# A two-layer mixture-of-experts kernel: 128 stationary columns in small down blocks, one branch around the overflow loop, and down products block by block

### Which function is being tuned?

```python
def _L0_ffn_ref(hidden_states, ln_weight, router_weight, gate_up_proj, down_proj, shared_gate_w, shared_up_w, shared_down_w):
    x = _rmsnorm(hidden_states, ln_weight).reshape(-1, H)
    logits = x @ router_weight
    probs = jax.nn.softmax(logits, axis=-1)
    top_vals, top_idx = jax.lax.top_k(probs, TOP_K)
    aff = jnp.zeros((T, E), x.dtype).at[jnp.arange(T)[:, None], top_idx].set(top_vals)
    gu = jnp.einsum('th,ehi->eti', x, gate_up_proj)
    gate, up = jnp.split(gu, 2, axis=-1)
    h = jax.nn.silu(gate) * up
    expert_out = jnp.einsum('eti,eih->eth', h, down_proj)
    routed = jnp.einsum('te,eth->th', aff, expert_out)
    sh = jax.nn.silu(x @ shared_gate_w) * (x @ shared_up_w)
    shared = sh @ shared_down_w
    return (routed + shared).reshape(B, S, H)
```

### Which lines change?

There are three parts. A block of at most 64 rows keeps 128 columns of the stationary operand, where these still lie within the tensor; the surplus rows of the PSUM bank are not read. That holds for the third block of the windows of 304, 288 and 272 rows, and not for that of 320. The down products of a window run block by block and not step by step with the blocks inside. All engines have one branch around the overflow loop (shown for DVE; SyncE, GpSimd, ScalarE and TensorE have the same).

```diff
+            def down_full(to, par, kk, b0, n):
+
+                flat = hT_f.bitcast(F16)
+                n0 = 4 * CH + kk * C
+                for hh, wh in ((0, 0), (0, 1), (1, 0)):
+                    h0 = (kk * 2 + hh) * n + b0
+                    last = pe.matmul(to[:, :], flat[:, h0:h0 + P], wbuf[:, par, wh, n0:n0 + C],
+                                     start=(kk == 0 and hh == 0 and wh == 0), stop=(kk == KD - 1 and hh == 1))
+                return last
+
...
-                for kk in range(KD):
-                    if kk % 4 == 0:
-                        converted(w, 4 + kk // 4)
-                    pe.wait_ge(s_hlo, unit0[w] + (kk // 2 + 1 if per == 1 else kk + 1))
-                    for b, (b0, m) in enumerate(blocks[w]):
-                        last = down_k(bank[4 + b], par, kk, b0, m, n)
-                        if kk == KD - 1:
-                            last.then_inc(s_down, 1)
-                    if w + 1 == NSW and kk in (3, 5, 7) and (kk - 3) // 2 < len(blocks[NSW]):
-                        rows_T(NSW, (kk - 3) // 2)
+                for b, (b0, m) in enumerate(blocks[w]):
+                    for kk in range(KD):
+                        if b == 0 and kk % 4 == 0:
+                            converted(w, 4 + kk // 4)
+                        if b == 0:
+                            pe.wait_ge(s_hlo, unit0[w] + (kk // 2 + 1 if per == 1 else kk + 1))
+                        if m <= P // 2 and (2 * KD - 1) * n + b0 + P <= 2 * 2560:
+                            last = down_full(bank[4 + b], par, kk, b0, n)
+                        else:
+                            last = down_k(bank[4 + b], par, kk, b0, m, n)
+                        if w + 1 == NSW and b == 1 and kk in (1, 3, 5) and kk // 2 < len(blocks[NSW]):
+                            rows_T(NSW, kk // 2)
+                    last.then_inc(s_down, 1)
...
             nov = dve.value_load(ntile[0:1, 0:1], min_val=0, max_val=MAXOV)
-            with dve.Fori(0, MAXOV) as t:
-                with dve.If(t < nov):
...
-                dve.end_ifs()
+            with dve.If(nov > 0):
+                with dve.Fori(0, MAXOV) as t:
+                    with dve.If(t < nov):
...
+                    dve.end_ifs()
+            dve.end_ifs()
```

More of the change, by code:

```diff
@@ L503, in _ @@
             nov = sp.value_load(ntile[0:1, 0:1], min_val=0, max_val=MAXOV)
[L504 to L512, removed]
+            with sp.If(nov > 0):
+                with sp.Fori(0, MAXOV) as t:
+                    with sp.If(t < nov):
+                        rk = sp.value_load(tab[0:1, bass.ds(t, 1)], min_val=0, max_val=E0 - 1)
+                        e = sp.value_load(ordi[0:1, bass.ds(rk, 1)], min_val=0, max_val=E0 - 1)
+                        sp.wait_ge(s_vend, t + 1)
+                        sp.dma_start(xs[:, 0, :].bitcast(I32), xs_dram[bass.ds(t * P + OVB, P), :]).then_inc(s_xsl[0], 16)
+                        for c in range(NPC):
+                            load_chunk(vst[:, c, :], s_vw, e, c)
+                    sp.end_ifs()
+            sp.end_ifs()
             for m in range(E1 + 1):
@@ L613, in _ @@
             nov = pool.value_load(ntile[0:1, 0:1], min_val=0, max_val=MAXOV)
[L614 to L623, removed]
+            with pool.If(nov > 0):
+                with pool.Fori(0, MAXOV) as t:
+                    with pool.If(t < nov):
+                        pool.wait_ge(s_slot, t + (ROUTED + 1))
+                        pool.wait_ge(s_osb, t + (ROUTED + 1))
+                        pool.sem_inc(s_adding, 1)
+                        pool.indirect_dma_start(acc_dram, bass.IndirectOffsetOnAxis(slot[:, 0, 0:1], 0), osb[:, 0, :], None,
+                                                compute_op=ALU.add).then_inc(s_ost, 16)
+                        pool.wait_ge(s_ost, t * 16 + (16 * ROUTED + 16))
+                        pool.sem_inc(s_vend, 1)
+                    pool.end_ifs()
+            pool.end_ifs()
             link(pool.memset(mhalf[:, :], -0.5))
@@ L840, in _ @@
             nov = act.value_load(ntile[0:1, 0:1], min_val=0, max_val=MAXOV)
[L841 to L859, removed]
@@ new lines, in _ @@
+            with act.If(nov > 0):
+                with act.Fori(0, MAXOV) as t:
+                    with act.If(t < nov):
+                        act.wait_ge(s_vend, t + 1)
+                        act.wait_ge(s_vw, t * 160 + 160)
+                        for c in range(NPC):
+                            act.activation(wbuf[:, 1, 0, c * CH:(c + 1) * CH], vst[:, c, :], ACT.Copy, scale=WSCALE)\
+                                .then_inc(s_hi, 1)
+                        act.wait_ge(s_xtr, t + (BLOCKS + 1))
+                        act.copy(xT(0, P), bank[7][:, :].bitcast(F16).rearrange("p (k n) -> p k n", n=P)).then_inc(s_xTs, 1)
+                        for q in range(4):
+                            act.wait_ge(s_gu, t * 8 + (2 * UNITS + 2 * q + 1))
+                            if q >= 2:
+                                act.wait_ge(s_h, t * 4 + (UNITS + q - 1))
+                            act.activation(sil[:, q % 2, 0:2 * P], bank[2 * (q % 2)][:, 0:2 * P], ACT.Silu,
+                                           scale=1.0 / WSCALE).then_inc(s_sil, 1)
+                            act.wait_ge(s_h, t * 4 + (UNITS + q + 1))
+                            act.copy(hT(P)[:, 2 * q:2 * q + 2, 0, :],
+                                     hbuf[:, q % 2, 0:2 * P].rearrange("p (k n) -> p k n", k=2)).then_inc(s_hhi, 1)
+                    act.end_ifs()
@@ new lines, in _ @@
+            with dve.If(nov > 0):
+                with dve.Fori(0, MAXOV) as t:
+                    with dve.If(t < nov):
+                        rk = dve.value_load(tab[0:1, bass.ds(t, 1)], min_val=0, max_val=E0 - 1)
+                        dve.wait_ge(s_xsl[0], t * 16 + (LOADS0 + 16))
+                        dve.tensor_scalar(pw[:, 0, 0:1], ext(0)[:, bass.ds(rk, 1)], 1.0, None, ALU.mult)
+                        dve.tensor_scalar(slot[:, 0, 0:1], ext(0)[:, E0:E0 + 1], 1.0, None, ALU.mult).then_inc(s_slot, 1)
+                        for c in range(NPC):
+                            dve.wait_ge(s_hi, t * NPC + (PIECES + c + 1))
+                            dve.scalar_tensor_tensor(out=wbuf[:, 1, 1, c * CH:(c + 1) * CH], in0=vst[:, c, :],
+                                                     scalar=WSCALE, in1=wbuf[:, 1, 0, c * CH:(c + 1) * CH],
+                                                     op0=ALU.mult, op1=ALU.subtract).then_inc(s_lo, 1)
+                        for q in range(4):
+                            dve.wait_ge(s_gu, t * 8 + (2 * UNITS + 2 * q + 2))
+                            dve.wait_ge(s_sil, t * 4 + (UNITS + q + 1))
+                            dve.scalar_tensor_tensor(out=hbuf[:, q % 2, 0:2 * P], in0=bank[2 * (q % 2) + 1][:, 0:2 * P],
+                                                     scalar=1.0 / WSCALE, in1=sil[:, q % 2, 0:2 * P],
+                                                     op0=ALU.mult, op1=ALU.mult).then_inc(s_h, 1)
+                            dve.wait_ge(s_hhi, t * 4 + (UNITS + q + 1))
+                            at = hT(P)[:, 2 * q:2 * q + 2]
+                            dve.tensor_tensor(at[:, :, 1, :], hbuf[:, q % 2, 0:2 * P].rearrange("p (k n) -> p k n", k=2),
+                                              at[:, :, 0, :], ALU.subtract).then_inc(s_hlo, 1)
+                        dve.wait_ge(s_down, t + (BLOCKS + 1))
+                        dve.wait_ge(s_slot, t + (ROUTED + 1))
+                        dve.tensor_scalar(osb[:, 0, :], bank[4][:, :], pw[:, 0, 0:1], 1.0 / WSCALE, ALU.mult, ALU.mult)\
+                            .then_inc(s_osb, 1)
+                    dve.end_ifs()
@@ L1909, in _ @@
             nov = pe.value_load(ntile[0:1, 0:1], min_val=0, max_val=MAXOV)
[L1910 to L1931, removed]
@@ new lines, in _ @@
+            with pe.If(nov > 0):
+                with pe.Fori(0, MAXOV) as t:
+                    with pe.If(t < nov):
+                        pe.wait_ge(s_xsl[0], t * 16 + (LOADS0 + 16))
+                        for j in range(2 * CC):
+                            last = pe.transpose(bank[7][:, j * (P // 2):(j + 1) * (P // 2)].bitcast(F16),
+                                                xs[:, 0, j * P:(j + 1) * P], ident16[:, :])
+                        last.then_inc(s_xtr, 1)
+                        pe.wait_ge(s_xTs, t + (BLOCKS + 1))
+                        for q in range(4):
+                            pe.wait_ge(s_lo, t * NPC + (PIECES + q + 1))
+                            if q >= 2:
+                                pe.wait_ge(s_sil, t * 4 + (UNITS + q - 1))
+                            gate_up(bank[2 * (q % 2)], 0, 1, 0, (2 * q, 2 * q + 1), P).then_inc(s_gu, 1)
+                            if q >= 2:
+                                pe.wait_ge(s_h, t * 4 + (UNITS + q - 1))
+                            gate_up(bank[2 * (q % 2) + 1], 0, 1, 1, (2 * q, 2 * q + 1), P).then_inc(s_gu, 1)
```

(6 more changed lines are left out.)

### What does the profiler show before the change?

One profiled execution on the slowest core, in us unless ns is written; L12 is line 12 of the kernel. 1 busy time (PEld: TensorE's weight loads), 2 busy tenths in 40 slices (PEclk: granted clock), 3 DMA queues, 4 the chain that ended last, 5 costly groups with the idle time before them and its releaser, 6 DMA issues.

```text
span 1157.2 us, 16845 instructions
## 1 busy us (share of the span) xinstructions
PE 930.2 (80%) x6135; PEld 613.5 (53%) x6135; DVE 667.9 (58%) x1278; ACT 509.6 (44%) x649; POOL 196.6 (17%) x199
## 2 busy tenths in 40 slices
PE   6854899999999999999999999999993032815653
PEld 4321587776655655665675777788881021701211
DVE  5342746825645555555645666556650587776973
ACT  3411241125534533534543545554530599334651
POOL 2000001173010110110011010011111000347554
PEclk8986989999999999999999999999997555655665
DMA  9992000656666466466566767677651355014118
GB/s 338 317 369 97 0 2 1 211 206 234 206 191 207 129 188 204 129 186 211 160 181 186 236 221 217 209 244 220 213 181 18 128 191 203 1 50 168 37 63 192
DMA packets 136786, 195.18 MB, mean 169 GB/s; under 512 B 10017, under 2 KB 85921, under 8 KB 136450
## 3 DMA queue, kind: packets, MB, share of 16 engines
q1 hardware_dynamic: 124544, 163.48, 42.4%
q0 software_dynamic: 11184, 30.33, 10.7%
q10 hardware_dynamic: 978, 0.30, 0.1%
HBM read 145.88 MB, written 48.20 MB: 168 GB/s over the span
## 4 chain that ended last, share of the span: by engine, by line
PE 51%; DVE 17%; issue 8%; DMA 7%; POOL 6%; ACT 6%; another core or an unknown queue 3%; DVEq 1%; SPq 1%; POOLq 0%; ACTq 0%
PE ps L1835 25%; PE ps L1845 18%; DMA xbs<-xs_rows 3%; POOL xs_rows L599 3%; DVE wbuf L1253 2%; ACT wbuf L796 2%; DMA area<-n_L_ffn_shared_up_w_dram 2%; PE ps L1757 2%; PE ps L1825 1%; POOL xg_rows L661 1%; PE ps L1731 1%; DMA area<-og_rows,back 1%; DVE hbuf L1233 1%; POOL area L685 1%
## 5 line engine op out<-in xcount | busy, mean ns | idle before, releaser
L1835 PE MATMUL ps<-area,wbuf 128*128 128x256 f16 (+6 forms) x3840 | 448.1, 278 | 1.8 <-ACT area L786 1.8
L1835 PEld LDWEIGHTS ps<-area,wbuf 128*128 128x128 f16 x3840 | 374.4, 98 | 67.7 <-issue 3.4
L1253 DVE SCALAR_TENSOR_TENSOR wbuf<-area,wbuf 128x2048 f16<-128x2048 f32 x96 | 217.2, 2290 | 109.6 <-ACT wbuf L796 109.6
L1845 PE MATMUL ps<-wbuf,area 128*128 128x512 f16 (+6 forms) x1152 | 265.0, 380 | 0.0
L1845 PEld LDWEIGHTS ps<-wbuf,area 128*128 128x128 f16 (+6 forms) x1152 | 105.0, 100 | 151.0 <-issue 49.1
L796 ACT ACTIVATE wbuf<-area 128x2048 f16<-128x2048 f32 x96 | 179.9, 1905 | 0.0
L608 POOL DMA_INDIRECT acc_rows<-xbs,slot x40 | 60.8, 1521 | 553.6 <-DVE xbs L1280 429.3
L767 ACT ACTIVATE sil<-ps 128x512 f32<-128x512 f32 (+6 forms) x112 | 53.7, 480 | 168.5 <-PE ps L1835 168.5
L1233 DVE SCALAR_TENSOR_TENSOR hbuf<-ps,sil 128x512 f32<-128x512 f32 (+6 forms) x112 | 61.6, 550 | 88.2 <-PE ps L1835 88.1
L774 ACT CAST area<-hbuf 128x512 f16<-128x512 f32 (+2 forms) x48 | 29.1, 607 | 124.4 <-DVE hbuf L1233 124.4
L777 ACT CAST area<-hbuf 128x304 f16<-128x304 f32 (+3 forms) x64 | 27.8, 435 | 98.8 <-DVE hbuf L1233 98.8
(11 more groups left out here) (341 smaller groups left out, 923.8 us busy)
## 6 DMA issues: line engine op xcount, KB each, us to landing
area<-_L_ffn_gate_up_proj_dram SPq DMA_DIRECT2D x128, 512.0 KB, 4.5
area<-in_L_ffn_down_proj_dram SPq DMA_DIRECT2D x32, 1024.0 KB, 6.8
xs_rows<-area SPq DMA_DIRECT2D x1, 17457.0 KB, 52.4
area<-in_L_ffn_Wg_dram SPq DMA_DIRECT2D x8, 1024.0 KB, 5.7
xbs<-xs_rows SPq DMA_DIRECT2D x28, 264.5 KB, 7.9
area<-in_L_ffn_Wd_dram SPq DMA_DIRECT2D x8, 512.0 KB, 6.5
acc_rows<-rtb POOLq DMA_DIRECT2D x1, 2304.0 KB, 15.5
wbuf<-in_x_dram SPq DMA_DIRECT2D x4, 512.0 KB, 6.2
```

What stands on the lines that cost most here:

```text
L1253: dve.scalar_tensor_tensor(out=wbuf[:, at, 1, c * CH:(c + 1) * CH], in0=stage[:, n % NSTG, :], scalar=WSCALE, in1=wbuf[:, at, 0, c * CH:(c ...
L1835: last = pe.matmul(to[:, j * n:(j + 1) * n], wbuf[:, par, wh, n0:n0 + P], xT(at, n)[:, xh * CC + k, :], start=first, stop=(k == CC - 1 and ...
L1845: last = pe.matmul(to[0:m, :], hT(n)[:, kk, hh, b0:b0 + m], wbuf[:, par, wh, n0:n0 + C], start=(kk == 0 and hh == 0 and wh == 0), stop=(kk ...
```

### How fast was the old version?

| what | value |
|---|---|
| median of three runs | 1158.22 us |
| profiled execution | 1159.06 us |
| its span | 1157.2 us |
| TensorE matmuls busy | 930.2 us (80%) |
| DVE busy | 667.9 us (58%) |
| ScalarE busy | 509.6 us (44%) |
| GpSimd busy | 196.6 us (17%) |
| chain that ended last, TensorE's share | 51% |
| down matmuls (L1845) | 1152 of them, 265.0 us busy |
| gate and up matmuls (L1835) | 3840 of them, 448.1 us busy |
| mean granted TensorE clock | 0.869 of full speed |

### What was expected?

From 296 to 656 us TensorE's own pace was taken to set the time. Down stages 12 us, earlier reload 16.5 us and 0.5 us more summed to 29 us, so 1129 us, range 1123 to 1138.

### Did it help?

The edit saved 2.5% of the run time.

The kernel took 1128.61 us (median of four runs, 1127.49 to 1130.30) against 1157.98 us for the kernel before (four runs, 1155.50 to 1159.21). The ratio is 0.975, with a 95% interval of 0.973 to 0.9771, and the difference is 29.4 us, or 2.5%. The profiled execution took 1128.59 us, with a span of 1126.5 us, 30.7 us under the span before.

A forecast was written before the change was run, and what follows sets the result against it.

The forecast's parts named there:

- The gain in the down stages: Down stages of the seven windows given 128 columns in their third block: 1.7 us saved in each, 12 us in all.
- up to 1.7: Extra gain in us, if the switch between widths is what costs, since the new block order all but removes it.
- The pace argument: Down stage of three blocks: at 0.216 us per matmul, as with two blocks, 72 would take 15.54 us, not 17.27.
- The loop: Behind the windows: the empty overflow loop holds the engines, so the reload of acc_rows starts only at 901.41 us.
- The last scatter-add: Behind the last block: next to hold the reload; lands 5.6 us after issue, near 885 us with the new block order.
- The reload: Reload of acc_rows ahead of the second layer: starts 16.5 us sooner, and the chain behind it shifts by the same.
- 16.5 us for this stretch: From the last down matmul to DVE's start on the second layer: the reload moves from 901.4 to 885 us.
- Waits for low halves of h: Down stages block by block: narrower windows may wait some tenths for the last unit, about 1 us in all, mostly returned.

### Why was the prediction right, and in which steps it was not?

The forecast was 1129 us, within 1123 to 1138; measured were 1128.6. The main cause of the 29.4 us is two gains in different places (30.7 us in the profiled executions). In the down stages it is about 13.5 us, because TensorE no longer pays for changes between narrow and wide stationary operands. Behind the last down matmul it is about 18 us, of which the branch around the 32 empty loop rounds gives 12.9 us by itself, and the order of the blocks 5 us more once the branch is there.

- **The gain in the down stages was said to be 12 us, plus up to 1.7.** It was 13.5 us in the profiles (565.5 to 552.0 us from the first routed down stage to the last down matmul). The pace argument held: 48 matmuls take 10.36 us, so 72 should take 15.5 and not 17.27 us.
- **The 12 us were booked to the 128 columns, and only the last 1.7 us to the order of the blocks. That division missed.** The forecast left open whether the width or the switch costs, and did not see that the order alone removes nearly all of it. With the blocks one after another and all third blocks left narrow, the stages took 15.76 us instead of 17.27; with 128 columns in the old order they took 15.64 us. Either part alone removes the cost, and in the changed kernel the widened operand saves only about 0.1 us a window within the stage and as much behind it. What costs is a change of width. The step order has 15 of them in a stage of three blocks and one behind it, and (17.27 - 15.65) / 15 = 0.11 us for each, 15.65 us being the stage in which all operands have 128 columns. The block order leaves one in the stage, and 15.65 + 0.11 = 15.76 us is what is measured. A second block of 112 columns brings no such cost (10.36 us for 48 matmuls). The 0.1 us between 15.54 and 15.65 stands in the first 48 matmuls of a stage, 10.47 us, where the narrow transposes of a third block come right ahead; that this is one more switch is not shown.
- That agrees with the Trainium skill, TensorEngine Tiling (Array Packing): "When to Use Tiling" sets the bound for column tiling at 64 columns of the stationary side, and "Key Properties" says that changing the tiling mode drains TensorE. In the runs the bound lies between 64 and 96 columns. That the 0.42 us pause of the weight load, 0.11 us net, is this drain is not shown by itself. The Trainium skill, TensorE: Matmul & The Clock Gate ("Weight-path perf modes"), has fast weight loads only for 128 columns; the trace agrees that 112-column loads are longer (130 ns against 98 ns), but they are hidden behind matmuls 216 ns apart.
- **The loop was said to hold the reload of acc_rows until DVE leaves it, and the last scatter-add to be next in line.** Both held. With the branch alone the reload starts 4.2 us after the last scatter-add was issued; without the branch the stretch from the last down matmul to DVE's start is 30.3 us with the new order of the blocks and 30.1 us with the old. One empty round of DVE's loop takes 0.66 us in the chain of the kernel before, and 32 of them 21 us. The same piece of the round, one round apart:

```profile
884.43 0.24 issue
...
885.09 0.23 issue
```

- The Trainium skill, Advanced Engine Details and Errata ("Control Flow Timing"), puts one compare-and-branch at 108 ns. A round has the loop's own test as well as that of the tile, and its 0.66 us is several times that figure.
- **The last scatter-add was said to land 5.6 us after its issue, near 885 us on the old clock of the kernel, 7.1 us after the last down matmul. This term was mis-sized.** It was issued 1.9 us behind that matmul (the forecast had about 1.1) and landed after 7.5 us, so that the reload started 9.5 us behind the matmul. The branch frees SyncE, too, which now loads 1.5 MB of weights of the second layer at 866.3 us, beside the scatter-add. The first fence is from the chain of the changed kernel, its last two adds and the reload; the second is from the chain of the kernel with the branch alone, its last two adds:

```profile
861.03 4.79 DMA acc_rows<-xbs,slot
...
866.60 7.51 DMA acc_rows<-xbs,slot
...
874.18 2.72 DMA wbuf<-acc_rows
```

```profile
873.03 8.65 DMA acc_rows<-xbs,slot
...
882.47 4.13 DMA acc_rows<-xbs,slot
```

  In the changed kernel the first add, without a load beside it, took 4.8 us, and the second, with it, 7.5 us. With the branch alone the load fell on the first, which took 8.7 us, and the second, without it, took 4.1 us. GpSimd waited 7.9 us for that first add, and in the kernel before, with the same order and no load there, 4.2 us. The load's share was not run by itself.
- **The reload was taken to last as long as before.** Its first piece was there after 2.7 us and not 6.6. In all four kernels with the branch it took 2.6 to 2.8 us, with the weight load sent 7.9 us or more ahead of it; in the two without the branch it took 6.6 and 6.8 us, with the weight load sent directly ahead. These 3.9 us less and the 2.4 us by which the reload started later than forecast (9.5 against 7.1) work against each other, which is why a forecast of 16.5 us for this stretch met 17.9. That the sum came so close is in part luck: it was closer than its terms.
- **Waits for low halves of h were put at 1 us in all.** TensorE had no such wait on the matmul side; at the weight loads it had one of 0.3 us in the routed windows and one of 0.6 us in the shared ones.
- **What the forecast had not seen** is a longer row load ahead of the first routed window. These are the row loads in the chain, of the kernel before and of the changed one:

```profile
290.31 7.60 DMA xbs<-xs_rows
```

```profile
286.80 9.76 DMA xbs<-xs_rows
```

  In the three kernels with the block order it takes 9.8 to 10.3 us from issue to landing, and in the three with the old order 7.3 to 7.8. TensorE waits 3.1 us for these rows in the changed kernel where it waited 1.4, and the next 48 matmuls take 7.73 us instead of 6.52. So although the load goes out 3.5 us sooner than before, the first routed down stage starts at 312.64 us and before at 312.36. With the block order SyncE also sends the eight gate and up loads ahead of it within 9.9 to 10.2 us instead of 12.2 to 12.5; that these denser loads are what holds the rows up was not tested.

### What carries over to other kernels?

When blocks of unequal height are multiplied in turn, compare the time per matmul with that of equal blocks: if it is higher, group the narrow ones together before padding them, since in the down stages grouping alone gave nearly everything here (15.76 us a stage, against 15.65 us with padding and 17.27 us before). Count what an empty loop with a runtime bound costs per round and on which engine its exit is awaited, and put one test around it. When a wait in front of shared DMA is removed, list what else it held back: here a 1.5 MB weight load was released together with the critical scatter-add, and the add beside it took 3 to 4 us more than one without it.

### What did the runs show of the hardware?

- A switch between float16 stationary operands of 128 and of 64 or fewer columns costs 0.11 us net with 512 moving columns. Into the narrow block it is the 15.76 us of a stage against 15.65, out of it the 12.51 us of the next 96 matmuls against 12.40. Blocks of 96 or 112 columns beside one of 128 have no such pause.
- TensorE's granted clock fell around a wait of 3.1 us. The stretches around the first routed window (stretch, us, then busy times by engine; the last three numbers are the granted clock, the DMA share and GB/s), of the changed kernel:

```profile
280.00:294.00 14.00, 13.49 (x99) 9.38 (x96) 10.12 (x10) 7.00 (x8) 0.00 (x0) 1.00 1.09 360
294.00:297.00 3.00, 0.40 (x4) 0.40 (x5) 1.65 (x6) 1.25 (x3) 0.00 (x0) 0.93 1.02 302
297.00:305.00 8.00, 8.00 (x54) 5.54 (x52) 3.19 (x3) 4.15 (x5) 0.00 (x0) 0.81 0.34 117
305.00:312.00 7.00, 7.00 (x58) 5.17 (x57) 3.80 (x6) 3.63 (x5) 0.00 (x0) 1.00 0.35 118
```

  TensorE was busy 0.40 of 3 us, and the mean granted clock of the next 8 us is 0.81 of the full 2.4 GHz, a mixture with the 1.2 GHz level, at 8.00 us busy. In the kernel before, the wait there was 1.4 us and the clock stayed at 1.00, as its line shows, and the 48 matmuls took 6.52 us: the lower clock costs 1.2 us.

```profile
297.00:305.00 8.00, 7.05 (x58) 5.23 (x59) 4.85 (x9) 4.30 (x6) 0.00 (x0) 1.00 0.42 138
```

  The two other kernels with the block order (that with narrow third blocks and that without the branch) waited 3.4 and 3.5 us there, with 0.83 and 0.91 over the same 8 us. With 128 columns in the old order a wait of 2.7 us at 814 us left the clock at 1.00.
- In the chains of the four kernels with the branch, the indirect scatter-add of one block took 4.1 to 4.9 us with no weight load beside it and 7.5 to 8.8 us beside the 1.5 MB load.
